# Attention and routed experts on one core: thresholds by top-eight rounds over 160 candidates, sums as additions, paced idle matmuls, and the last stage by pairs of tiles

### What does this kernel compute?

```python
x = _layernorm(x + attention(x))                       # T = 2048 tokens, D = 128
# experts: E = 32, TOPK = 2, cap = int(1.25 * T / E) = 80
h = gelu(concat([xf, _stats(xf)]) @ r1_w.T + r1_b)
probs = softmax(h @ r2_w.T)
topp, topi = top_k(probs, 2)
wnorm = topp / topp.sum(-1, keepdims=True)
score = where(routed, probs, -inf)
idx = argsort(-score, axis=0)[:cap].T                  # the 80 best tokens of each expert
xe = xf[idx]
up = einsum('eci,eji->ecj', xe, w_up); gate, upv = split(up, 2)
ye = einsum('ecj,eoj->eco', silu(gate) * upv, w_down)
out = zeros.at[idx].add(w[..., None] * ye)             # + the group adapters a_up, a_down, scaled by 0.05
x = _layernorm(x + out)
```

### What does the change do?

- `routed_d` and `x1_d` keep token `n*128 + p` in row `p*16 + n` instead of row `n*128 + p`; the gather and scatter indices follow. `routed_d` is loaded by eight pairs of tiles, both of a token's expert rows in one DMA, instead of eight DMAs of one row set for four tiles.
- The 80th largest is found by an elementwise maximum of two lists against two reversed ones, which leaves 2 x 80 candidates, and ten rounds of MAX8 and MATCH_REPLACE8 over the 160. The merging network is gone.
- The sums of the masks over four tiles are two additions each, not a reduction.
- TensorE runs three idle matmuls behind each of the rounds 4 to 9 over the quarters; two later blocks of idle matmuls have 17 and 5 instead of 20 and 6.
- In the last stage tiles 12 to 15 get their mean and variance on VectorE by pairs, their inverse roots come before that of tiles 8 to 11, and the stores are five. Up to 13 gathered chunks have a semaphore of their own instead of 16.

The diff:

```diff
--- before.py
+++ after.py
@@ -45,7 +45,7 @@
 CHUNKS = E * CAP // P
 PERIOD = 8
 SHIFTS = 112
-FLIGHT = 16
+FLIGHT = 13
 NWIDE = SHIFTS + P + 64
 
 C_ID, C_UT, C_ONE, C_IO, C_HEAD, C_SLOT, C_P = 0, 128, 256, 384, 512, 544, 552
@@ -65,7 +65,7 @@
 PROJECT_AT = 6, 9, 29
 QUAD = 32
 LENGTH_BANK, GATE_BANK = 2, 2
-WARM = 11, 5, 8, 10, 14, 14, 26, 20, 6, 4, 8, 6, 5
+WARM = 11, 5, 8, 10, 14, 14, 26, 17, 5, 4, 8, 6, 5
 
 X1T_BANK, STAT_BANK = (4, 5, 0, 6), (1, 2, 3, 1)
 EARLY_LOGITS, LATE_LOGITS = 4, 5
@@ -206,13 +206,14 @@
         routed = sb("routed", [P, NT, E], F32, router)
         seg, segtop, segT = sb("seg", [P, 4 * P], F32, router), sb("segtop", [P, CAP], F32, router), sb("segT", [CAP, P], F32, router)
         cand, thr80, thrb = sb("cand", [E, 4, CAP], F32, router), sb("thr80", [E, 1], F32, router), sb("thrb", [E, P], F32, router)
-        merged = [sb(f"merged{i}", [E, 2, P], F32, router) for i in range(2)]
+        pool80 = sb("pool80", [E, 2, CAP], F32, router)
         gt, eq = sb("gt", [P, NT, E], BF16, router), sb("eq", [P, NT, E], BF16, router)
         pos, pos2 = sb("pos", [P, NT, E], F32, router), sb("pos2", [P, 2, NT, E], F32, router)
         posk, poskbf = sb("posk", [P, 2, NT], F32, router), sb("poskbf", [P, 2, NT], BF16, router)
         hotc = [sb(f"hotc{k}", [P, NT, CAP], BF16, router) for k in range(2)]
         hote = [sb(f"hote{k}", [P, NT, 3 * E], BF16, router) for k in range(2)]
         slots, dest, wrap = sb("slots", [CAP, 3 * E], F32, router), sb("dest", [CAP, E], F32, router), sb("wrap", [CAP, E], F32, router)
+        pairs = sb("pairs", [P, 4, 2, E], BF16, router)
         gslots = sb("gslots", [CAP, E], F32, router)
         router.close()
         xrow = sb("xrow", [P, CHUNKS, D])
@@ -234,12 +235,12 @@
                  "x_biased y_ps y_ready0 var_ready rstd_ready ln_done x1_stored power_set "
                  "x1T_ps x1T_ready stat_abs st_step st_sum stats_ready st_root statT_ps statT_ready h_ps h_ready "
                  "logits_ps lg_ready exps_ready score_ready scoreT_ps sel_ready keyed "
-                 "seg_top seg_topT segT_ready seg_all thr_ready thrT_ps ranked prefix_ps hots_ready slots_ps "
+                 "seg_round seg_top seg_topT segT_ready seg_all thr_ready thrT_ps ranked prefix_ps hots_ready slots_ps "
                  "wide_in wide_rounded gslots_ready gidx_ps dispatch_ready xT2_ps xT2_ready mean_ready shift_ready last_done dev_summed summed up_ps silu_done act_ready down_ps y_ready scattered "
                  "zero_set zero_stored out_stored "
                  ).split()
         s = {n: sem(n) for n in names}
-        routed_in = [sem(f"routed_in{q}") for q in range(4)]
+        routed_in = [sem(f"routed_in{pair}") for pair in range(NT // 2)]
         x_rows = [sem(f"x_rows{c}") for c in range(FLIGHT)]
         w_in = [sem(f"w_in{g}") for g in range(RING)]
         stacks_in = [sem(f"stacks_in{u}") for u in range(2)]
@@ -386,7 +387,7 @@
 
             for q in range(4):
                 sp.wait_ge(s["ln_done"], q + 1)
-                sp.dma_start(x1_d.rearrange("(n p) d -> p n d", p=P)[:, 4 * q:4 * q + 4, :],
+                sp.dma_start(x1_d.rearrange("(p n) d -> p n d", n=NT)[:, 4 * q:4 * q + 4, :],
                              xres[:, 4 * q:4 * q + 4, :]).then_inc(s["x1_stored"], 16)
 
             sp.dma_start(wide_s[:, :], consts[0:CAP, NCONST + NSEL * P:]).then_inc(s["wide_in"], 16)
@@ -397,18 +398,17 @@
             sp.wait_ge(s["router_in"], 64)
 
             sp.wait_ge(s["scattered"], 16 * E)
-            back = routed_d.rearrange("(k n p) d -> p k n d", k=2, p=P)
-            for q in range(4):
-                for k in range(2):
-                    sp.dma_start(rt[:, k, 4 * q:4 * q + 4, :], back[:, k, 4 * q:4 * q + 4, :]).then_inc(routed_in[q], 16)
-            for q in range(4):
+            back = routed_d.rearrange("(k p n) d -> p k (n d)", k=2, p=P)
+            for pair in range(NT // 2):
+                sp.dma_start(rt[:, :, 2 * pair:2 * pair + 2, :].rearrange("p k n d -> p k (n d)"),
+                             back[:, :, 2 * pair * D:2 * (pair + 1) * D]).then_inc(routed_in[pair], 16)
+            for q, (n0, n1) in enumerate(((0, 4), (4, 8), (8, 12), (12, 14), (14, 16))):
                 if q < 3:
                     sp.wait_ge(s["ln_done"], 4 + q + 1)
                 else:
-                    sp.wait_ge(s["last_done"], 1)
-                sp.dma_start(out.rearrange("(n p) d -> p n d", p=P)[:, 4 * q:4 * q + 4, :],
-                             xres[:, 4 * q:4 * q + 4, :]).then_inc(s["out_stored"], 16)
-            sp.wait_ge(s["out_stored"], 64)
+                    sp.wait_ge(s["last_done"], q - 2)
+                sp.dma_start(out.rearrange("(n p) d -> p n d", p=P)[:, n0:n1, :], xres[:, n0:n1, :]).then_inc(s["out_stored"], 16)
+            sp.wait_ge(s["out_stored"], 16 * 5)
 
 
         @block.tensor
@@ -696,6 +696,9 @@
                 mm = pe.transpose(PS[:, 1, n * P:(n + 1) * P], scn[:, n, :, :].rearrange("p s e -> p (s e)"), ident)
             mm.then_inc(s["scoreT_ps"], 1)
 
+            for k in range(3, CAP // 8 - 1):
+                pe.wait_ge(s["seg_round"], k + 1)
+                keep_warm(3, 6)
             pe.wait_ge(s["seg_top"], 1)
             pe.transpose(PS[0:CAP, 2, 0:P], segtop[:, :], ident).then_inc(s["seg_topT"], 1)
             pe.wait_ge(s["segT_ready"], 1)
@@ -946,13 +949,13 @@
                     ins = act.activation(xres[:, n, :], xres[:, n, :], ACT.Identity, bias=ssum[:, n:n + 1], scale=lrstd[:, n:n + 1])
                 ins.then_inc(s["ln_done"], 1)
 
-            for q in range(4):
+            for q in range(3):
                 act.wait_ge(s["mean_ready"], q + 1)
                 for n in range(4 * q, 4 * q + 4):
                     act.activation(sq[:, n, :], xres[:, n, :], ACT.Square, bias=lsum[:, n:n + 1],
                                    accum_out=lss[:, n:n + 1]).then_inc(s["dev_summed"], 1)
-                if q >= 2:
-                    normalised(q - 2)
+                if q:
+                    normalised(q - 1)
             normalised(2)
 
 
@@ -1279,30 +1282,22 @@
                     dve.max(top, left).then_inc(s["seg_top"], 1)
                 else:
                     step(dve.max(top, left))
-                    step(dve.match_replace(seg[:, :], top, left, -2.0))
+                    dve.match_replace(seg[:, :], top, left, -2.0).then_inc(s["seg_round"], 1)
+                    dve.wait_ge(s["seg_round"], k + 1)
             dve.wait_ge(s["seg_topT"], 1)
             dve.tensor_copy(segT[:, :], PS[0:CAP, 2, 0:P]).then_inc(s["segT_ready"], 1)
             dve.wait_ge(s["seg_all"], 1)
             step(dve.tensor_copy(cand[:, :, :], PS[0:E, 3, 0:4 * CAP].rearrange("e (s c) -> e s c", s=4)))
 
 
-            alone, both = P - CAP, slice(P - CAP, CAP)
-            for ins in (dve.tensor_copy(merged[0][:, :, 0:alone], cand[:, 0:2, 0:alone]),
-                        dve.tensor_tensor(merged[0][:, :, both], cand[:, 0:2, both], backwards(cand[:, 2:4, both]), ALU.max),
-                        dve.tensor_copy(merged[0][:, :, CAP:], backwards(cand[:, 2:4, 0:alone]))):
-                pass
-            step(ins)
-
-            now, distance = 0, P // 2
-            while distance:
-                old, new = (merged[i][:, :, :].rearrange("e s (a h d) -> e (s a) h d", h=2, d=distance) for i in (now, 1 - now))
-                dve.tensor_tensor(new[:, :, 0, :], old[:, :, 0, :], old[:, :, 1, :], ALU.max)
-                step(dve.tensor_tensor(new[:, :, 1, :], old[:, :, 0, :], old[:, :, 1, :], ALU.min))
-                now, distance = 1 - now, distance // 2
-            best = merged[now]
-            step(dve.tensor_tensor(cand[:, 0, :], best[:, 0, 0:CAP], backwards(best[:, 1:2, 0:CAP]).rearrange("e a c -> e (a c)"),
-                                   ALU.max))
-            step(dve.tensor_reduce(thr80[:, :], cand[:, 0, :], AX.X, ALU.min))
+            step(dve.tensor_tensor(pool80[:, :, :], cand[:, 0:2, :], backwards(cand[:, 2:4, :]), ALU.max))
+            left = pool80[:, :, :].rearrange("e a c -> e (a c)")
+            for k in range(CAP // 8):
+                top = cand[:, 0, 8 * k:8 * k + 8]
+                step(dve.max(top, left))
+                if k < CAP // 8 - 1:
+                    step(dve.match_replace(left, top, left, -2.0))
+            step(dve.tensor_copy(thr80[:, :], cand[:, 0, CAP - 1:CAP]))
 
             dve.tensor_scalar(thrb[:, :], cst[0:E, C_ONE:C_ONE + P], thr80[:, 0:1], None, ALU.mult).then_inc(s["thr_ready"], 1)
             dve.wait_ge(s["thrT_ps"], 1)
@@ -1311,8 +1306,9 @@
                 for m, (mask, op) in enumerate(((gt, ALU.is_gt), (eq, ALU.is_equal))):
                     dve.tensor_tensor(mask[:, :, :].rearrange("p (s n) e -> p s n e", n=4), score, thr, op).then_inc(s["ranked"], 1)
                     dve.wait_ge(s["ranked"], 2 * m + 1)
```

(89 more changed lines are left out.)

### What does the profiler show before the change?

How to read it: one execution, slowest core, us unless ns; L and a number is a source line. 1 busy time by engine, 2 the same in 40 slices (tenths; PEclk the granted TensorE clock), 3 DMA queues, 4 the chain that set the end, 5 groups by cost and what they waited for, 6 DMA issues and landing times.

```text
span 445.9 us, 6800 instructions
## 1 busy us (share of the span) xinstructions
PE 385.5 (86%) x2485; PEld 173.0 (39%) x2490; DVE 215.9 (48%) x454; ACT 295.5 (66%) x307; POOL 87.1 (20%) x89
## 2 busy tenths in 40 slices
PE   8899999999999999999999999896068899999400
PEld 3332222222222222222432332443024499999400
DVE  4851442144134413430578878778988122222063
ACT  3879999999999999999789989453000023223136
POOL 3200040000000000000002021012500577764412
PEclk9999999999999999999999999966569899999855
DMA  6559465399105600053400000010000179930063
GB/s 189 153 136 256 152 190 80 53 269 426 74 10 87 95 2 0 0 86 49 61 24 26 1 13 13 0 32 1 1 0 0 26 72 255 372 119 10 16 189 94
DMA packets 23862, 40.46 MB, mean 91 GB/s; under 512 B 3927, under 2 KB 17070, under 8 KB 23838
## 3 DMA queue, kind: packets, MB, share of 16 engines
q1 hardware_dynamic: 21346, 38.24, 31.4%
q0 software_dynamic: 1664, 1.72, 3.9%
q10 hardware_dynamic: 828, 0.20, 0.2%
HBM read 30.04 MB, written 11.01 MB: 92 GB/s over the span
## 4 chain that ended last, share of the span: by engine, by line
PE 68%; DVE 13%; ACT 9%; DMA 4%; issue 3%; SPq 1%; POOL 1%; ACTq 0%; DVEq 0%; POOLq 0%
PE PS L583 22%; PE PS L562 21%; ACT probs L871 6%; PE PS L768 6%; PE PS L421 3%; PE PS L787 3%; PE PS L773 2%; DVE seg L1282 2%; PE PS L615 1%; PE PS L788 1%; DVE segtop L1281 1%; DMA qst<-shift_d 1%; PE PS L663 1%; DMA rt<-routed_d 1%; DVE xres L1370 1%
## 5 line engine op out<-in xcount | busy, mean ns | idle before, releaser
L871 ACT ACTIVATE probs<-PS 128x1536 f32<-128x1536 f32 (+1 forms) x176 | 236.8, 1415 | 16.5 <-PE PS L562 14.4
L583 PE MATMUL PS<-probs,vst 128*32 128x512 f32 x1024 | 136.3, 605 | 0.2 <-ACT probs L871 0.2
L562 PE MATMUL PS<-qst,kst 34*128 34x512 f32 x512 | 122.1, 462 | 3.6 <-ACT probs L871 2.4
L562 PEld LDWEIGHTS PS<-qst,kst 34*128 34x128 f32 x512 | 50.0, 184 | 123.2 <-ACT probs L871 101.4
L935 ACT ACTIVATE sil<-PS 128x320 f32<-128x320 f32 (+1 forms) x32 | 11.8, 370 | 76.3 <-PE PS L768 73.9
L1085 DVE LOAD_MASK_SELECT den<-PS x15 | 0.2, 14 | 118.0 <-PE PS L583 118.0
L1087 DVE RECIPROCAL den<-den 128x512 f32<-128x512 f32 x15 | 50.3, 3353 | 0.5
L583 PEld LDWEIGHTS PS<-probs,vst 128*32 128x32 f32 x1024 | 20.1, 108 | 47.4 <-issue 46.1
L421 PE MATMUL PS<-zero 128*128 128x512 bf16 x114 | 33.6, 457 | 2.2 <-DVE zero L961 1.4
L1425 POOL COPY vst<-v_s 128x256 f32<-128x256 f32 x8 | 3.2, 399 | 155.4 <-PE PS L583 135.1
L1488 POOL DMA_INDIRECT routed_d<-yrow,sidx x32 | 29.2, 912 | 17.4 <-ACT yrow L927 10.0
(11 more groups left out here) (232 smaller groups left out, 352.6 us busy)
## 6 DMA issues: line engine op xcount, KB each, us to landing
ring<-in_wgroups SPq DMA_DIRECT2D x16, 960.0 KB, 10.3
qst<-qparts_d SPq DMA_DIRECT2D x28, 128.0 KB
kst<-kparts_d SPq DMA_DIRECT2D x28, 128.0 KB
kparts_d<-k_high SPq DMA_DIRECT2D x4, 512.0 KB, 6.1
routed_d<-zero SPq DMA_DIRECT2D x8, 256.0 KB, 3.1
rt<-routed_d SPq DMA_DIRECT2D x8, 256.0 KB, 4.5
xT_s<-in_xT SPq DMA_DIRECT2D x2, 512.0 KB, 5.8
qparts_d<-q_high SPq DMA_DIRECT2D x2, 512.0 KB, 5.2
```

Source lines behind the costliest of these rows:

```text
L562: mm = pe.matmul(PS[:, 3 * (g % 2) + k % GU, :], kst[u][rows, pair, c * P:(c + 1) * P].bitcast(F32R), qst[u][rows, pair, ih * QH:(ih + 1) ...
L583: mm = pe.matmul(PS[32 * hd:32 * hd + 32, 6 + u, :], vst[u][:, c, hd, :], probs[:, of % ERING, k % GU, :], start=(c == 0), stop=(c == BT - 1),
L871: act.activation(probs[:, g % ERING, 0:n, :], PS[:, 3 * (g % 2):3 * (g % 2) + n, :], ACT.Exp, scale=SCALE).then_inc(s["exp_done"], 1)
```

### What were the times without the change?

| | us |
|---|---|
| median of 3 runs | 447.73 (446.6 to 449.15) |
| profiled execution, time | 447.68 |
| profiled execution, span | 445.9 |

### What happened to the run time?

Change in run time: +1.1%.

The changed kernel takes 453.19 us (median of 8 runs, 450.48 to 455.42), the kernel before 447.88 us beside it (8 runs, 446.49 to 450.83): ratio 1.011, 95% interval 1.0077 to 1.0144, so slower by 1.1%. The profiled execution has a span of 452.7 us.

The account below looks back on a forecast made before the run. The prediction took the kernel, where the change acts, to be one serial chain, not a loaded engine. Its terms, +3.0, -0.6, -0.5, +0.3, -0.6 and +0.3, summed to plus 1.9 us: 449.6 us, range 447.3 to 451.4.

Parts of the forecast that it names:

- rounds instead of the network: Threshold search: nine rounds over 160 candidates, last maximum, opening maximum and copy take 7.7 us against 4.65 for the network; plus 3.0.
- sums: Mask sums: each reduction of 1.01 us becomes two short additions estimated at 0.7; minus 0.6 us for both.
- clock, put behind the counts: TensorE behind the prefix counts: the clock may fall earlier there; plus 0.3 us.
- rounds over the quarters and transposes: Five transposes between the top-eight stages run at 0.50 clock; idle matmuls during the rounds keep some of it; minus 0.5 us.
- first tokens: Idle matmuls of 7.10 us hold back the first tokens; four fewer, until the second gather lands, give minus 0.6 us.
- last stage: Tail: paired loads start additions 0.5 us earlier; more waits, pair variances and late tiles 8 to 11 cancel that; fifth store; plus 0.3.
- clear loss: Whole kernel: the outcome that the change makes it slower; chance 0.42.
- no clear change: Whole kernel: the outcome that the time stays within half a per cent; chance 0.44.

### Why was the prediction wrong?

**The main cause.** The kernel became slower because ten top-eight rounds over 160 candidates take 3.1 us more than the merging network of seven steps, on a serial stretch that nothing hides: from the copy of the candidates to the broadcast of the threshold 8.2 us instead of 5.1. With that one part put into the kernel before, the time rose by a ratio of 1.0093 (1.0052 to 1.0133), and with the network put back into the changed kernel the ratio was 1.0024 (0.9988 to 1.006), against 1.011 for the whole change. The medians of the kernel with that one part and of the kernel before beside it are 4.7 us apart (451.85 and 447.12), more than the 3.1 of the stretch; where the rest lies no trace shows.

In one of the two profiles of the changed kernel the granted clock is low from 19.8 to 30 us, long before anything that the change touches. Called the early fall below, it costs some 4 us. Two profiles without it, one of each kernel, divide the 4.6 us between them (450.5 against 445.9) so:

| term | forecast | measured in these two profiles |
|---|---|---|
| rounds instead of the network | +3.0 | +3.1 |
| broadcast to the end of the prefix counts | -0.6 (sums) +0.3 (clock, put behind the counts) | +1.1 |
| rounds over the quarters and transposes | -0.5 | -0.7 |
| first tokens | -0.6 | -0.9 |
| last stage | +0.3 | +1.0 |
| ahead of the change | 0 | +1.0 |
| sum | +1.9 | +4.6 |

The forecast was 449.6 us, plus 1.9, with 451.4 as the upper bound; the median was 453.19. It held a clear loss and no clear change to be about equally likely. The direction of the sum was right, its size was not, and the range was missed. Of the 8 runs three, at 450.5 to 450.9 us, lie within the range, one at 451.9 just above it, and the four of the upper band 3 us and more above it.

**The rounds: right.** The cost of an instruction over 160 elements was read from MAX8 at 32 and 512 elements (177 and 695 ns) as 315 ns, and 295 ns for the replacement; they took 316 and 297. The page "Vector Engine (DVE) Microarchitecture Reference" of the Trainium skill says, in its section "3.9 The match/index hardware and the swap-based sort pattern", that MATCH_VALUE_LOAD is the load that has to come ahead of a match instruction. The traces agree: each replacement had one before it, 92 ns over the quarters and 79 ns over the 160 candidates, a fixed part of a round that narrower data don't take away.

**The step that failed: the clock ahead of the prefix counts.** The forecast let the clock fall earlier only behind the prefix counts, and put 0.3 us on it. It fell ahead of them. The longer threshold search left TensorE idle for 5.6 us, and the clock went to 0.50 before the counts, which at that level pace the stretch. With the network put back into the changed kernel it fell too, after 2.5 us without work, as the block of 14 idle matmuls behind the paced ones ran at full clock and ended early; with the rounds put alone into the kernel before, unpaced, it fell as well. So either of the two parts can come with the fall; each was seen in one profile. In the kernel before, the same block began at half clock and lasted until 332.25 us, 0.6 us ahead of the broadcast's matmul, and the clock was still up at the end of the counts. With 36 idle matmuls instead of 14 in that block the clock stayed at 1.00, the ratio to the kernel before was 1.005 (1.0012 to 1.0088), and the stretch from the broadcast to the end of the counts took 3.96 us instead of 5.24 and 5.97: 1.3 to 2.0 us for the clock. This also shows where the gain of the additions went. At full clock the stretch was 0.9 us shorter than the 4.87 of the kernel before, more than the 0.6 forecast; at half clock VectorE waited for TensorE and the gain was gone. In the changed kernel the last counts ran into 344.93 us, while VectorE had its last sum at 343.27.

**The early fall: not foreseen.** In the profile beside the measurement (span 452.7 us against 445.9) 4.1 of the 6.8 us lie ahead of everything that the change touches: the granted clock fell at 19.8 us and came back at 30, though from 12 us on the weight loads and the instructions of VectorE, ScalarE and GpSimd had started at the same times, to 0.02 us, as in the kernel before, whose clock stayed up. Four of the 8 runs measured had a mean clock of 0.921 and took 454.5 to 455.4 us, the others 450.5 to 451.9. The kernel before has an upper band too, at 450.3 to 451.2 us, so it is no work of the change alone, and four such runs of 8, against one of 450.83 us among the 8 of before, lifted the difference of the medians. That the upper band is the early fall is an inference from its 4 us: of seven profiles two show the fall, one of the changed kernel and one with the network put back, and both are of runs in the upper band of their kernel; but the one taken without the paced idle matmuls has a mean clock of 0.923 and no such fall. The Trainium skill, "TensorE: Matmul & The Clock Gate", section "What's actually happening", says that the clock gate follows TensorE's recent activity, but by a measure that runs free of the kernel's start, so that the point of change differs from run to run. These traces agree with it: the same instructions at the same times, and a fall in one execution and none in another. The range of the forecast had no room for it.

**The last stage: under-sized.** It was put at plus 0.3 us and took 1.0 more. The paired loads brought the first data sooner, as forecast (2.76 us from the first issue to the first addition instead of 3.55, 0.8 us sooner where 0.5 was forecast). But tiles 8 to 11 come last: VectorE has their variance ready only behind the statistics of the second pair, and their inverse root waits behind those of both pairs. The timeline of the last stage, in the profile of the changed kernel without the early fall:

```profile
443.15 1.81 POOL L1470 TENSOR_TENSOR lrstd<-lss,power 128x2 f32<-128x2 f32 x2 [1.48 <-DVE lss L1384]
443.92 0.60 DVE L1413 TENSOR_SCALAR xres<-xres,moments,lrstd 128x128 f32<-128x128 f32 x2 [0.33 <-POOL lrstd L1470]
445.00 0.16 DVE L1428 TENSOR_TENSOR ssum<-lsum,lrstd 128x4 f32<-128x4 f32 x1 [0.48 <-POOL lrstd L1470]
445.20 1.65 ACT L949 ACTIVATE xres<-xres,ssum,lrstd 128x128 f32<-128x128 f32 x4 [2.01 <-DVE ssum L1428]
```

ScalarE had their squares at 441.6 us, and could normalise them only from 445.20, 3.6 us later, 2.0 of them idle; three of the five stores wait for that in the order of the program. The normalisation ended 20.1 us behind the first load instead of 19.1, and the stage took 23.2 to 23.8 us in five profiles with the new stage against 22.8 in two with the old one. This is read from the traces; no run has the order of the roots put back.

**The first tokens: right at half clock, nothing at full clock.** Minus 0.6 us was put down to fewer idle matmuls ahead of them (17 and 5 instead of 20 and 6). In both profiles of the table above (forecast against measured) the clock is at 0.50 during the first 3 us of these matmuls, and they are what holds back the transposes of the first tokens. Their pieces in the two chains of waits:

```profile
348.38 7.10 PE PS L421 x25
...
352.63 6.47 PE PS L421 x22
```

The first line is the kernel before, the second the changed one. The second gather had landed at 354.04 and 358.53 us, and the transposes began 1.3 us behind it before and 0.4 us behind it with the change: 0.9 us from the shorter blocks. At full clock they bring nothing: with the rounds put alone into the kernel before, which still has its 26 idle matmuls, the stretch was 1.2 us shorter too (8.49 us instead of 9.69), and so it was in the profiles of the changed kernel and its variants where the clock stayed high (8.50 to 8.52). There the first tokens came with their gather. The size of this term hung on the clock, of which the forecast said nothing here.

**Open.** The 1.0 us ahead of the change in the two profiles of the table lies at 290 to 310 us. There the clock is low for 17.1 us in the changed kernel (291.3 to 308.4 us) and for 13.7 in the kernel before (293.5 to 307.1); why is not shown. The upper band holds 7 of 17 runs with the change and 11 of 55 of the kernel before; so few can't say whether the change makes it more frequent.

### What carries over to other kernels?

Count a serial search by its rounds times the fixed plus the per-element part of each instruction: seven steps of two instructions, 0.52 us together, beat ten rounds of 0.76 us, however simple the rounds look. When a serial stretch on one engine grows, look at what TensorE does meanwhile: an idle block sized for the old stretch ends too early, and the next matmuls can run at half clock and eat a gain made beside them. Where the granted clock can fall in a stretch ahead of the change, compare runs of like mean clock, or the profiles stretch by stretch, before giving the difference of medians to the change.

### What did the runs show of the hardware?

A MAX8 on VectorE cost 177, 316 and 695 ns for 32, 160 and 512 float elements, the 160 on 32 partitions and the others on 128: a straight line of 1.08 ns an element. An addition of two bf16 operands took 226 ns for 128 and 291 ns for 256 elements, a reduction of 512 to 128 took 1014: the two additions that replace it cost 517 together, half the price. In two executions of one program the granted clock of TensorE fell at 19.8 us in one and not in the other; against the kernel before, whose instructions started at the same times to 0.02 us from 12 us on and whose clock stayed up, what followed came 4.1 us later. In two profiles the clock fell within a stretch of 5.6 us in which TensorE had no work, 2.7 and 5.0 us after it began, and in a third 0.5 us behind one of 2.5 us. The eight pieces of the prefix counts took 4.4 us at half clock and 2.5 at full clock.
